# Another order of TensorE's steps, and key stack loads in pieces of 3.2 KB, in a four-layer attention kernel on eight cores

**Trace summary.** One profiled execution on the slowest core, in us unless ns is written; L12 is line 12 of the kernel. 1 busy time (PEld: TensorE's weight loads), 2 busy tenths in 40 slices (PEclk: granted clock), 3 DMA queues, 4 the chain that ended last, 5 costly groups with the idle time before them and its releaser, 6 DMA issues.

```text
span 498.0 us, 15118 instructions; the slowest of 8 cores (474.0 to 498.0 us)
## 1 busy us (share of the span) xinstructions
PE 437.4 (88%) x6146; PEld 301.6 (61%) x6146; DVE 306.8 (62%) x758; ACT 289.4 (58%) x417; POOL 70.8 (14%) x91
## 2 busy tenths in 40 slices
PE   3889989858999589888987869999999999899987
PEld 2478858636666356556656547765655665666654
DVE  5662575423988268671046634987977888788910
ACT  1341463724336338487784643167779588768784
POOL 7016065000843000000008000000000000000000
PEclk9998787867888668899999987999899999999999
DMA  7981047900019840000006860000000000000000
GB/s 204 315 279 48 1 112 132 146 11 1 2 32 197 150 89 3 1 3 3 3 0 177 133 91 1 1 3 3 3 3 3 1 5 3 1 3 3 9 3 7
DMA packets 6067, 27.20 MB, mean 55 GB/s; under 512 B 1281, under 2 KB 2434, under 8 KB 5140
## 3 DMA queue, kind: packets, MB, share of 16 engines
q1 hardware_dynamic: 6002, 26.24, 23.9%
HBM read 18.72 MB, written 7.52 MB: 53 GB/s over the span
## 4 chain that ended last, share of the span: by engine, by line
PE 71%; ACT 12%; DVE 8%; issue 7%; DMA 1%; SPq 0%; DVEq 0%; ACTq 0%
PE banks L1149 18%; PE banks L1165 10%; PE banks L1128 10%; PE banks L1090 9%; ACT probs L1369 4%; PE banks L831 4%; PE banks L1072 3%; ACT q_stack L1362 2%; PE banks L860 2%; PE banks L1173 2%; PE banks L889 2%; PE banks L991 1%; PE banks L909 1%; DVE guess L1431 1%; PE banks L853 1%
## 5 line engine op out<-in xcount | busy, mean ns | idle before, releaser
L1369 ACT ACTIVATE probs<-banks 128x1024 f32<-128x1024 f32 (+1 forms) x172 | 172.1, 1022 | 64.8 <-PE banks L1128 61.5
L1581 DVE TENSOR_REDUCE chunk_max<-banks 128x1 f32<-128x512 f32 x288 | 178.8, 684 | 40.1 <-PE banks L1090 39.0
L1149 PE MATMUL banks<-probs,v_ones 128*16 128x128 f32 (+1 forms) x2752 | 117.0, 290 | 18.7 <-issue 14.2
L1165 PE MATMUL banks<-zeros 128*128 128x256 bf16 (+5 forms) x580 | 88.4, 279 | 19.4 <-ACT o_sums L1374 13.0
L1090 PE MATMUL banks<-k_stack,q_stack 64*128 64x512 bf16 x288 | 95.9, 402 | 2.9 <-ACT q_stack L1362 1.9
L1149 PEld LDWEIGHTS banks<-probs,v_ones 128*16 128x16 f32 (+1 forms) x2752 | 63.9, 99 | 51.9 <-issue 25.4
L1128 PE MATMUL banks<-q_stack,k_stack 64*128 64x128 bf16 (+1 forms) x1248 | 78.0, 224 | 0.3 <-ACT q_stack L1346 0.3
L1165 PEld LDWEIGHTS banks<-zeros 128*128 128x128 bf16 (+1 forms) x580 | 52.9, 102 | 39.8 <-issue 22.3
L1128 PEld LDWEIGHTS banks<-q_stack,k_stack 64*128 64x128 bf16 (+1 forms) x1248 | 52.2, 98 | 15.5 <-issue 11.1
L791 POOL TENSOR_TENSOR x<-x,biases 128x128 f32<-128x128 f32 x12 | 5.5, 455 | 303.8 <-DVE xn L1443 303.8
L1090 PEld LDWEIGHTS banks<-k_stack,q_stack 64*128 64x128 bf16 x288 | 24.1, 94 | 31.8 <-issue 23.8
(11 more groups left out here) (195 smaller groups left out, 489.5 us busy)
## 6 DMA issues: line engine op xcount, KB each, us to landing
k_image<-k_parts SPq DMA_DIRECT2D x36, 200.2 KB
k_stack<-k_image SPq DMA_DIRECT2D x6, 1201.5 KB, 17.1
main_weights<-in_weights_main SPq DMA_DIRECT2D x1, 2304.0 KB, 13.8
const_bits<-in_const_bits SPq DMA_DIRECT2D x1, 1536.0 KB, 21.2
k_stack<-in_weights_proto SPq DMA_DIRECT2D x1, 1408.0 KB, 17.5
k_stack<-in_weights_sequence SPq DMA_DIRECT2D x1, 1284.5 KB, 11.8
k_stack<-in_fixed_rows SPq DMA_DIRECT2D x6, 200.2 KB
ctx_rows<-in_ctx SPq DMA_DIRECT2D x1, 832.0 KB, 13.5
```

The costliest lines, as they stand in the source:

```text
L1149: ins = pe.matmul(ob[32 * j:32 * j + VW, half(par)], vx[VALUES_OF[u]][0:r, t, 2 * (GP * g + j) + par, :], probs[0:r, PROBS_AT[made] % 2, a ...
L1165: pe.matmul(ob[:, T:T + cols], zeros[rows_of, 0:D], zeros[rows_of, 0:cols], start=False, stop=False, skip_group_check=True)
L1369: act.activation(p[0:r, :], buf[0:r, :], ACT.Exp, scale=SCALE8).then_inc(st_read, 1)
L1581: dve.tensor_reduce(chunk_max[:, j, par, c:c + 1], buf, AX.X, ALU.max).then_inc(ring_read["dve"], 1)
```

**Timings so far.**

| what | us |
| --- | --- |
| median of 3 runs (502.29 to 512.53) | 502.36 |
| the profiled execution's own time | 501.47 |
| its span on the slowest core (2) | 498.0 |
| span of the fastest core (6), at a mean granted clock of 0.971 | 474.0 |
| spans of the others | 483.3 to 497.3 |
| TensorE busy, matmuls | 437.4 (88%) |
| VectorE busy | 306.8 (62%) |
| ScalarE busy | 289.4 (58%) |
| share of TensorE in the chain that ended last | 71% |
| share of "issue" in that chain | 7% |

**Computes.**

```python
def attend(q, k, v):      # 16 heads of 8, softmax over all keys
    return softmax(q @ k.T * 8 ** -0.5) @ v
x = x + gate * (experts_of(ln(x), prototypes=ctx, anchor=cond) @ out_w + out_b)   # L0, prologue of the kernel
x = x + gate_a * attend(self q, k, v of mod(ln(x))) @ W_proj     # unit 0, 256 keys
x = x + attend(ln(x) @ W_qc, *(ln(ctx) @ W_kvc)) @ W_cproj       # unit 1, 1601 keys
x = x + gate_m * mlp(mod(ln(x)))                                 # mlp 0
x = x + attend(self of ln(x)) @ sa_wo + t_sa                     # unit 2, 256 keys
x = x + attend(ln(x) @ ca_wq, ctx @ ca_wk, ctx @ ca_wv, masked) @ ca_wo + t_ca   # unit 3, 1601 keys
x = x + mlp(ln(x)) + t_mlp                                       # mlp 1
x = x + attend(ada_ln(x) @ Wq, *(ada_ln(ctx) @ Wkv)) @ Wp        # unit 4, 1601 keys
```

**Change tried.** Two things. First, a table gives every kind of step (and some kinds by half of the queries) a lean in us; `plan()` adds it to the begin time when it sorts the options, so a step with a negative lean is taken earlier than its begin time says, one with a positive lean later. The test of which extra steps fit into spare time compares with the begin without lean, as it did. Second, the load of a key stack is issued with its rows cut by pair: each of the 48 rows of a load was one run of 8 x 1602 elements of 2 bytes (25.6 KB), and is now 8 runs of 1601 elements (3.2 KB); the padding column is no longer copied.

```diff
+LEAN = {"biases": 1.1, "hidden": 0.2, "mlp_out": -0.4, "self_stack": 0.8, "self_values": 0.8, "take": -1.2,
+        "turn": -0.1, "values": 0.2}
+LEAN_OF_HALF = {("mlp_out", 0): 0.3, ("neg", 0): -0.2, ("o_turn", 0): -0.5, ("project", 1): -0.3, ("self_max", 1):
+                0.2, ("self_stack", 0): 0.2, ("spread", 0): -0.2, ("stack", 0): 0.7, ("stack", 1): 0.3}
...
-                found.append((begin, rank, begin, begin + us, step, at))
+                lean = LEAN.get(step[0], 0.0) + LEAN_OF_HALF.get((step[0], (step + (0, 0))[2]), 0.0)
+                found.append((begin + lean, rank, begin, begin + us, step, at))
         found.sort(key=lambda option: option[0:2])
         spare = [option for option in found if option[5] is extras and all(
-            option[3] <= other[0] + SLACK_US for other in found if other is not option)]
+            option[3] <= other[2] + SLACK_US for other in found if other is not option)]
...
-                    sp.dma_start(stack(u)[p:p + HD * len(PRODUCTS)].rearrange("p a n -> p (a n)"),
-                                 k_images[n][par].rearrange("m d a n -> (m d) (a n)")).then_inc(k_loaded[u], 16)
+                    sp.dma_start(stack(u)[p:p + HD * len(PRODUCTS), :, 0:NC],
+                                 k_images[n][par].rearrange("m d a n -> (m d) a n")[:, :, 0:NC]).then_inc(k_loaded[u], 16)
```

**Effect.** The edit saved 4.8% of the run time.

The kernel takes 477.87 us (median of 4 runs, 475.48 to 480.34) against 502.93 us before; the ratio is 0.952 with a 95% interval of 0.9463 to 0.9578, so it is faster by 4.2 to 5.4%.

A forecast was written before the change was run, and what follows sets the result against it. TensorE was taken to bound the kernel, busy 437.4 of 498.0 us. From 502.4 us, 11 us for the pieces and 3 us for the order were taken off, giving 488 us, 8 times in 10 between 477 and 500.

The forecast's parts named there:

- 11 us for the pieces: At the key stack loads: smaller pieces shorten TensorE's gaps and low-clock time, 11 us taken of at most 22 us.
- 3 us for the order: Around the filler waits for the sums: the next head's values begin a little earlier, which gains 3 us.
- the change adds no matmul and removes none: On TensorE, busy 437.4 of 498.0 us: the change can only take away idle and low-clock time, largest at key stack loads.
- the 13.0 us of filler waits for the sums: Where fillers wait for the sums: the table of leads moves steps around these 13.0 us, for a gain of 3 us.
- TensorE waits for its own instructions in the gaps of 5 us: At the values matmuls on the slowest core: three issue gaps, 14.2 us together, read as instruction fetches held in DMA engines.
- such a fetch waits for the 25.6 KB piece in flight: At the 17.1 us load: instruction fetches stand behind 25.6 KB pieces and get in sooner behind 3.2 KB ones.
- the clock falls behind such a gap: After the 5.3 us gap: granted clock 0.50 for 6.6 us, before it 0.81; about 2.5 us lost per gap.
- the fastest core's 474.0 us: Fastest core, with 5.6 us of gaps at the values against 14.2, ends at 474.0 us; taken to support the 22 us.
- The way to no gain that was named: Fetches wait for their queue's turn, so gaps only move; the order delays chain steps between layers by 2 us: 504 us.

**Why the prediction was right in the time and wrong in the cause.**

The forecast was 488 us in a range of 477 to 500, faster by over 2% at 0.60; measured were 477.87 us, at the fast end of the range. Its two terms were 11 us for the pieces and 3 us for the order. The first was wrong in kind, the second too small by a factor of about seven. That their sum came within about 10 us of the measured time was luck: two errors of opposite sign.

**The main cause is the order of the steps.** With the new order alone and the loads as before, the kernel took 482.07 us against 504.4 us on the same chip, a ratio of 0.9568 (0.9421 to 0.9714); the whole change has 0.952. With the new loads alone it took 500.92 us, a ratio of 0.9965 (0.9883 to 1.0047), which is no difference that can be measured.

**What the order does** is best seen between the first and the second projection of unit 1, the attention over the 1601 context keys. The negated maxima of the unit's last head group let its scores start, and from then on a long run of scores, exponentials and values follows, which must end before the second projection. Core 2 of the kernel before (TensorE's instructions in order: start, length, line; L1072 is the stacks, L831 with neg_high the negated maxima, L1128 the scores, L1188 the projection):

```profile
225.29 0.69 PE L1048 MATMUL banks<-xT,main_weights 128*128 128x128 f32 x4
...
227.21 2.18 PE L1072 MATMUL banks<-parts,const_bits 128*128 128x128 bf16 x36
229.22 0.22 PE L831 MATMUL banks<-const_bits,neg_high 128*128 128x128 bf16 x1
...
230.42 0.83 PE L1072 MATMUL banks<-parts,const_bits 128*128 128x128 bf16 x12
231.09 0.79 PE L1165 MATMUL banks<-zeros 128*128 128x256 bf16 x6
231.90 0.40 PE L1128 MATMUL banks<-q_stack,k_stack 64*128 64x128 bf16 x8
...
250.20 0.49 PE L1188 MATMUL banks<-main_weights,o_norm 128*128 128x128 f32 x2
```

Core 6 of the new kernel:

```profile
222.52 0.22 PE L836 MATMUL banks<-const_bits,neg_high 128*128 128x128 bf16 x1
...
225.29 0.62 PE L1133 MATMUL banks<-q_stack,k_stack 64*128 64x128 bf16 x16
...
239.92 1.51 PE L1077 MATMUL banks<-parts,const_bits 128*128 128x128 bf16 x24
...
243.74 0.49 PE L1193 MATMUL banks<-main_weights,o_norm 128*128 128x128 f32 x2 [0.16 <-ACT o_norm L1382]
```

The first projection started at 209.1 and 205.7 us. Before, the projections and stacks of the next unit (L1048, L1072) and the fillers between them went ahead of the negated maxima, which came after 20.1 us (229.22 - 209.1). Now the negated maxima come after 16.8 us and the next unit's stacks behind the run (239.92). The stage fell from 41.8 to 38.1 us in the median. The same stage as a window on these two cores (busy time of TensorE's matmuls and weight loads, VectorE, ScalarE, GpSimd, then the granted clock, DMA share and GB/s), before and after:

```profile
209.06:250.20 41.14, 37.92 (x694) 26.80 (x690) 14.76 (x49) 31.78 (x47) 0.91 (x2) 1.00 0.01 2
205.67:243.74 38.07, 35.87 (x698) 23.88 (x694) 17.46 (x53) 32.40 (x46) 0.91 (x2) 1.00 0.01 3
```

The clock is full and the DMA engines are idle in both, so neither a clock nor a load explains these 3.1 us. With the table at work in this one stretch and nowhere else it took 34.0 us on every core, and the kernel's last projection started 6.5 us earlier. That is what shows the order in this stretch to be worth its time; that the negated maxima are the one step that matters in it is read from the traces and was not tested apart. In the next stage, up to the first projection of unit 2, the key projections of unit 4 stand between the short steps of unit 2 and not all ahead of them; it fell from 43.3 to 36.3 us.

**Step by step.** That the change adds no matmul and removes none and can only take idle and low-clock time away: wrong in one point. It removes none that computes a result, but it removed 191 filler matmuls. Much of TensorE's 437.4 busy us was filler, 88.4 us. I read a TensorE that is 88% busy, and 71% of the chain, as one with little to win but gaps, and gave the order only the 13.0 us of filler waits for the sums, of which 3.8 us went (9.2 us now). The waiting that the order could remove was idle plus filler, 60.6 + 88.4 = 149.0 us, and 21.9 us of it went. This is the mis-sized term: 3 us forecast, 21.7 us measured with the order alone (502.4 x (1 - 0.9568), with a wide interval of 14 to 29 us).

That TensorE waits for its own instructions in the gaps of 5 us, and that these stand in the DMA engines: a guess when it was made, and borne out by the trace. The profile marks one DMA queue "instruction", with 52 packets of 16 KB. In the gap of core 2 of the kernel before that ends at 105.39 us, this queue's packet started between 102.50 and 102.60 us (the first line, of that window) and took 0.883 x 16 x 0.1 = 1.4 us; TensorE went on 1.4 us after its end:

```profile
q8 instruction: 1, 0.02, 88.3%
105.39 0.83 PE L1149 MATMUL banks<-probs,v_ones 128*16 128x128 f32 x11 [5.29 <-issue]
```

All 21 issue waits of more than 1.5 us on the eight cores of that kernel end 1.3 to 1.8 us after such a packet has ended, and all 195 in the profiled executions of the eight kernels end 1.3 to 2.9 us after one. Of the time of the kernel before (from 40 us on), only 8% lies 1.3 to 2.0 us behind such an end, so this is no coincidence.

That such a fetch waits for the 25.6 KB piece in flight and gets in sooner behind pieces of 3.2 KB: wrong. This is the step that failed beside the mis-sized term. No row that was read beforehand spoke for the size of the pieces, and the gap did not end as soon as the engines were free: their share of 0.12 is the mean over the whole 5.3 us of it. With pieces of an eighth, a packet of the load took 0.35 us in place of 3.1 us, and yet the waits without a seen cause ("issue") at the values matmuls had a median over the cores of 9.1 us, 9.2 us before, and with the new loads alone a gap of 3.70 us stood in a window with a DMA share of 1.05. The Trainium skill, "DMA: Bandwidth & Descriptors", section "Queues, rings and completion order", has it that an engine changes between queue rows by packets of several descriptors and drains a whole packet first. If a packet held as many descriptors after the change, that turn would have become shorter too, and the gaps did not; how many it held, no run here shows. What does hold the fetch back stays open.

That the clock falls behind such a gap: right, and unchanged. The granted clock was 0.51 for 6.5 us behind the gap of 4.70 us on the slowest core of the new kernel. That is the lower of two levels, 1.2 GHz; the Trainium skill, "TensorE: Matmul & The Clock Gate", section "What's actually happening", names the same two levels and idleness as what leads to the lower one.

That the fastest core's 474.0 us bore out what the gaps cost: not sound. That core was ahead by 10.4 us at the first projection (105.4 against 115.8 us on the slowest), and ran at a higher clock up to there (0.91 against 0.77 from 50 to 105 us), so that the gaps alone do not account for its lead of 24 us.

The way to no gain that was named, a fetch that does not wait for the piece in flight, came true in so far as the gaps stayed (that it waits for its queue's turn was not shown); its second half, an order that costs 2 us, did not.

**Rivals that fell.** Fewer fillers as such: with the old order and two thirds of the filler blocks (1361, where the new order has 1379) the kernel took 502.01 us, a ratio of 1.0009 (0.9948 to 1.0070). A table of rules each good by itself: without the one lag of 0.2 us on the values steps it took 501.07 us, a ratio of 0.9915 (0.9868 to 0.9962), and one stage of 45.9 us became 63.4 us.

**What stays open.** The time of the slowest core fell by 25 us, the last projection's median start in the profiled executions by 19.9 us; some of the difference is the spread between executions. The stage from the second projection of unit 1 to the first of unit 2, (1,1) to (2,0), gained 7.0 us where the clock model inside `plan()` gave 3.6 us. In the median over the cores, fillers fell from 12.1 to 7.3 us and TensorE's idle time from 8.2 to 5.3 us in it; why by more than planned was not found out. A part of what is left is the clock: in the kernel before every core had a mean granted clock of 0.96 in this stage or in the one before it, (1,0) to (1,1), and the latter took 42.4 to 42.5 us on the four cores with 0.96 there and 41.1 to 41.2 us on the four with 1.00. In the new kernel all cores have 1.00 in both. From the second projection of unit 3 to the first of unit 4, where the plan promised 2.6 us and nothing was gained, it is the other way round: seven cores of the new kernel had 0.96 and took 45.9 to 46.1 us, the eighth had 1.00 and took 44.6 us, and before all had 1.00 and took 45.9 us.

**What to carry to other kernels.**

Where an engine is kept warm with filler work, count the filler as waiting before you say how much a new order can bring: here 88.4 of 437.4 busy us. An order made by a greedy rule from a small clock model is decided by near ties, so a table of offsets is a way to draw other orders and no set of rules: the whole order has to be judged, and this model's ends ranked the five orders that were run just as the last projections did (363.6, 347.1, 351.0, 356.7 and 369.8 us in the plan; 490.1, 470.2, 474.9, 483.6 and 495.1 us measured), though the whole time of the last was no longer than before (ratio 0.9915). In the stage that was looked at closely, what the traces point to is the step that opens its longest serial run: look for that step first, and keep long work of the next stage from going ahead of it.

**What the runs showed of the hardware that had not been expected.**

A load of 1.2 MB in rows of 3.2 KB landed in 18.1 us where rows of 25.6 KB landed in 17.1 us, and TensorE's gaps did not become shorter (issue waits at the values line 9.1 us, 9.2 us before). TensorE's waits of 1.5 to 10 us that the profile puts down to "issue" end 1.3 to 2.9 us after a 16 KB packet of the instruction queue, 195 times out of 195; so these packets, in the profile's DMA part, tell such a wait from others. Cutting TensorE's busy time by 13.9 us through fewer fillers changed neither the time (1.0009) nor, by much, the clock: the granted means of the cores were 0.913 to 0.943, where they were 0.898 to 0.971 before.
